# Centring the value weights on TensorE and reordering the opening of a fused attention and expert kernel

**Profile.** One profiled execution on the slowest core, in us unless ns is written; L12 is line 12 of the kernel. 1 busy time (PEld: TensorE's weight loads), 2 busy tenths in 40 slices (PEclk: granted clock), 3 DMA queues, 4 the chain that ended last, 5 costly groups with the idle time before them and its releaser, 6 DMA issues.

```text
span 549.4 us, 10539 instructions
## 1 busy us (share of the span) xinstructions
PE 521.5 (95%) x2633; PEld 433.8 (79%) x2633; DVE 465.3 (85%) x829; ACT 398.1 (72%) x682; POOL 93.8 (17%) x116
## 2 busy tenths in 40 slices
PE   3479999989999999999999999999999999999996
PEld 3367888868988888888888878888888878888884
DVE  5687989976647999999999998999999999999983
ACT  2576878862215888888888878888888878888885
POOL 6254870005214744000000020000000100000000
PEclk9698999999999999999999999999999999999999
DMA  9985875553545665555555555555555655555510
GB/s 247 212 239 146 223 173 129 125 125 107 155 129 136 174 179 134 134 134 124 129 129 132 123 151 125 130 134 129 125 124 130 171 123 125 125 130 134 115 55 23
DMA packets 62116, 76.71 MB, mean 140 GB/s; under 512 B 9152, under 2 KB 34512, under 8 KB 62096
## 3 DMA queue, kind: packets, MB, share of 16 engines
q1 hardware_dynamic: 56240, 67.79, 52.4%
q0 software_dynamic: 2176, 6.05, 3.6%
q10 hardware_dynamic: 3680, 2.63, 2.0%
HBM read 11.29 MB, written 4.72 MB: 29 GB/s over the span
## 4 chain that ended last, share of the span: by engine, by line
PE 87%; DVE 4%; ACT 3%; issue 2%; DMA 2%; SPq 1%; ACTq 1%; DVEq 0%
PE M L1027 10%; PE SC L1040 10%; PE OUT L1056 10%; PE OUT L1055 10%; PE OUT L1054 10%; PE SC L1041 10%; PE OUT L1082 9%; PE OUT L1106 2%; PE OUT L1105 2%; PE OUT L1107 2%; PE OUT L1171 2%; PE M L1171 2%; DVE negmax L840 1%; PE SC L1160 1%; DMA k_hl<-lo_made 1%
## 5 line engine op out<-in xcount | busy, mean ns | idle before, releaser
L686 ACT ACTIVATE probs<-SC 128x1024 f32<-128x1024 f32 x128 | 133.6, 1043 | 71.1 <-PE SC L1041 71.1
L848 DVE TENSOR_TENSOR p_lo<-probs,p_hi 128x1024 fp32r<-128x1024 f32 x128 | 156.7, 1225 | 26.2 <-ACT p_hi L695 25.9
L840 DVE TENSOR_REDUCE negmax<-M 128x1 f32<-128x512 f32 x256 | 164.2, 683 | 6.3 <-PE M L1027 2.6
L695 ACT ACTIVATE p_hi<-SC 128x1024 fp32r<-128x1024 f32 x128 | 134.7, 1052 | 0.1
L1040 PE MATMUL SC<-q_hh,k_hl 128*128 128x512 f32 x256 | 101.8, 398 | 1.8 <-DMA q_ml<-shift_rows 1.8
L1041 PE MATMUL SC<-q_ml,k_1h 128*128 128x512 f32 x256 | 101.0, 395 | 0.0
L1056 PE MATMUL OUT<-p_lo,xa_cur 128*128 128x512 f32 x252 | 100.5, 399 | 0.0
L1055 PE MATMUL OUT<-p_hi,xa_cur 128*128 128x512 f32 x252 | 100.4, 398 | 0.0
L1054 PE MATMUL OUT<-p_hi,xa_cur 128*128 128x512 f32 x252 | 100.3, 398 | 0.0
L1027 PE MATMUL M<-k_hl,q_hh 128*128 128x512 f32 x256 | 88.4, 424 | 10.1 <-DMA k_hl<-lo_made 6.7
L679 ACT ACTIVATE y_sb<-OUT,rden 128x128 f32<-128x128 f32 x256 | 80.6, 378 | 3.5 <-DVE rden L855 3.5
(11 more groups left out here) (168 smaller groups left out, 532.4 us busy)
## 6 DMA issues: line engine op xcount, KB each, us to landing
q_hh<-hi_made SPq DMA_DIRECT2D x124, 128.0 KB, 2.3
k_hl<-hi_made SPq DMA_DIRECT2D x62, 128.0 KB
k_hl<-lo_made SPq DMA_DIRECT2D x62, 128.0 KB
q_ml<-lo_made SPq DMA_DIRECT2D x62, 128.0 KB, 2.4
k_1h<-hi_made SPq DMA_DIRECT2D x62, 128.0 KB, 2.3
w_cur<-W SPq DMA_DIRECT2D x60, 128.0 KB
w_cur<-in_L_ffn_w SPq DMA_DIRECT2D x14, 256.0 KB, 2.9
xa_cur<-xa POOLq DMA_DIRECT2D x8, 256.0 KB, 3.3
```

The costliest lines, as they stand in the source:

```text
L686: act.activation(probs[half][:, :], SC[half][:, :], ACT.Exp, scale=SCALE)
L695: act.activation(p_hi[s.par][:, half * 2:half * 2 + 2, :].rearrange("p n t -> p (n t)"), SC[half][:, :], ACT.Exp, scale=SCALE).then_inc(p_ ...
L840: dve.tensor_reduce(negmax[:, j * 32:j * 32 + 1], M[j % 2], AX.X, ALU.max, negate=True).then_inc(max_ok, 1)
L848: dve.tensor_tensor(lo, probs[half][:, :], hi.bitcast(fp32), ALU.subtract).then_inc(p_lo_ok, 1)
```

**Starting point.**

| what | value |
|---|---|
| median of 3 runs | 551.34 us (549.33 to 551.36) |
| the profiled execution | 551.19 us, its span 549.4 us |
| PE (TensorE) busy | 521.5 us, 95% of the span |
| DVE (VectorE) busy | 465.3 us, 85% |
| ACT (ScalarE) busy | 398.1 us, 72% |
| POOL (GpSimd) busy | 93.8 us, 17% |
| chain that ended last | PE 87%, DVE 4%, ACT 3%, issue 2%, DMA 2% |

**Computes.**

```python
xn = layernorm(x)                                  # x: 4 batches x 512 tokens x 128
xq = einsum('btd,hrd->bthr', xn, Q)                # 16 heads, rank 64
xk = einsum('bud,hrd->buhr', xn, K)
attn = softmax(einsum('bthr,buhr->bthu', xq, xk) / sqrt(128))
a = einsum('bthu,bud,hde->bte', attn, xn, VO)      # VO: 16 x 128 x 128
gates = softmax(tokens @ wg)                       # 2048 tokens, 8 experts, top 1
# capacity 320 per expert; relu(rows @ w1 + b1) @ w2 + b2, scattered back times the gate
out = x + a + experts
```

**Patch.**

- **Centring.** Before, VO was loaded twice over DMA: once as it is, once as row 0 of each head broadcast to all 128 partitions (1 MB), and GpSimd subtracted. Now VO is loaded once into a raw buffer; TensorE multiplies it with a constant matrix "centre" (identity with -1 across row 0) in four fp32 products of 128x512, and ScalarE copies the four results to VOp.
- **Loads.** Q and K come in halves of 8 heads each; the first transposes wait for the first halves alone.
- **Projections.** Pair 3 of the first four projections moves up beside the other three, ahead of the maxima of head 0. Transposes of the second halves of Q and K go to other PSUM banks, and their low parts are made after the maxima of head 0.
- **First shift row.** SyncE issues it for head 0, not ScalarE.
- **Routing.** The VectorE chain of six operations in one place becomes four operations in steps 1 and 2, with two of the operations on GpSimd; the places product moves from before step 2 into step 3, and the gate reciprocal behind it.

```diff
-        WT = [OUT[1], OUT[0], M[0], M[1]]
+        WT = [OUT[1], OUT[0], SCbank[2], SCbank[3]]
+        first_proj = [OUT[1], SCbank[1], SCbank[0], OUT[0]]
+        VT = [M[0], M[1], OUT[1], SCbank[1]]
...
-                if b == 0:
-                    sp.dma_start(qk_raw[:, 0, :, :], Q.rearrange("(g two) r d -> (two r) g d", two=2)).then_inc(qk_raw_in, 16)
-                    sp.dma_start(qk_raw[:, 1, :, :], K.rearrange("(g two) r d -> (two r) g d", two=2)).then_inc(qk_raw_in, 16)
+                for g0, landed in ((0, qk_first_in), (4, qk_rest_in)) if b == 0 else ():
+                    for i, src in enumerate((Q, K)):
+                        sp.dma_start(qk_raw[:, i, g0:g0 + 4, :],
+                                     src.rearrange("(g two) r d -> (two r) g d", two=2)[:, g0:g0 + 4, :]).then_inc(landed, 16)
...
+            pool.tensor_copy(centre, ident[:, :]).then_inc(centre_ok, 1)
+            pool.wait_ge(centre_ok, 1)
+            pool.tensor_scalar(rows[1][0:1, 0, :], ident[0:1, :], -1.0, None, ALU.add).then_inc(centre_ok, 1)
...
-            pool.wait_ge(vo_in, 32)
-            pool.tensor_tensor(VOp[:, :, 0:D], VOp[:, :, 0:D], vo0[:, :, :], ALU.subtract).then_inc(vo_ok, 1)
...
+            pool.wait_ge(top_ok, 1)
+            pool.tensor_tensor(r3[:, 0, :, :], logits[:, :, :], over_e(r1[:, 0, :]), ALU.subtract).then_inc(gate_in_ok, 1)
+            pool.wait_ge(top_ok, 2)
+            pool.tensor_tensor(r3[:, 2, :, :], r3[:, 2, :, :], order[:, :].unsqueeze(1).to_broadcast([P, TILES, E]), ALU.mult)\
+                .then_inc(ordered_ok, 1)
...
-            act.dma_start(VOp[:, :, 0:D], VO.rearrange("h d e -> d h e")).then_inc(vo_in, 16)
-            act.dma_start(vo0[:, :, :], VO[:, 0:1, :].rearrange("h o e -> o h e").to_broadcast([D, H, D])).then_inc(vo_in, 16)
+            act.dma_start(vo_raw.rearrange("p (h e) -> p h e", h=H), VO.rearrange("h d e -> d h e")).then_inc(vo_in, 16)
...
                 if part == "scales":
+                    high_projection(0, -1, Step(0, 3))
                     w_high(2)
                     w_high(3)
+                    copy_values(0)
+                    copy_values(1)
+                    root(1, NT, TILES)
+
+                    act.activation(unused[:, :], ln[:, 0, 0:1], ACT.Exp)
+                    copy_values(2)
+                    copy_values(3)
                     act.wait_ge(wg_in, 16)
                     act.activation(wg_r[:, 0, :], wg_sb[:, :], ACT.Copy).then_inc(wg_hi_ok, 1)
-                    root(1, NT, TILES)
-
-                    act.activation(unused[:, :], ln[:, 0, 0:1], ACT.Exp)
...
-            statistics(1)
             w_low(0)
             w_low(1)
             low_tokens(0)
-            for b in range(2, B):
+            for b in range(1, B):
                 last = statistics(b)
...
                 if part == "scales":
+                    low_projection(0, -1, Step(0, 3))
                     moments(NT, TILES)
-                    w_low(2)
-                    w_low(3)
...
                 elif part == "tokens":
+                    w_low(2)
+                    w_low(3)
                     for b in range(1, B):
                         low_tokens(b)
...
+                elif part == "places":
                     dve.wait_ge(logits_read, 1)
-                    link(dve.tensor_reduce(r1[:, 0, :], logits[:, :, :], AX.X, ALU.max))
-                    dve.tensor_tensor(r3[:, 0, :, :], logits[:, :, :], over_e(r1[:, 0, :]), ALU.subtract).then_inc(gate_in_ok, 1)
-                    link(dve.tensor_tensor(r3[:, 2, :, :], logits[:, :, :], over_e(r1[:, 0, :]), ALU.is_equal))
-                    link(dve.tensor_tensor(r3[:, 2, :, :], r3[:, 2, :, :], order[:, :].unsqueeze(1).to_broadcast([P, TILES, E]), ALU.mult))
+                    dve.tensor_reduce(r1[:, 0, :], logits[:, :, :], AX.X, ALU.max).then_inc(top_ok, 1)
+                    dve.wait_ge(top_ok, 1)
+                    dve.tensor_tensor(r3[:, 2, :, :], logits[:, :, :], over_e(r1[:, 0, :]), ALU.is_equal).then_inc(top_ok, 1)
+                elif part == "gates":
+                    dve.wait_ge(ordered_ok, 1)
                     link(dve.tensor_reduce(r1[:, 1, :], r3[:, 2, :, :], AX.X, ALU.max))
                     dve.tensor_tensor(onehot[:, :, :], r3[:, 2, :, :], over_e(r1[:, 1, :]), ALU.is_equal).then_inc(onehot_ok, 1)
...
+            def centre_values(j):
+
+                if j >= 2:
+                    pe.wait_ge(lo_ok, j - 1)
+                pe.matmul(VT[j][:, 0:512], centre, vo_raw[:, j * 512:(j + 1) * 512], start=True, stop=True).then_inc(vo_made, 1)
...
-                            pe.wait_ge(w_ok, 4)
+                            pe.wait_ge(vo_copied, 2)
...
+                if isinstance(s.n, int) and s.n == 3:
+                    places()
...
             for part in steps(pe, one):
-                if part == "tokens":
-
-                    pe.wait_ge(lo_ok, 3)
-                    for b in range(1, B):
+                if part == "scales":
+                    project(Step(0, 3))
+                    pe.wait_ge(centre_ok, 2)
+                    pe.wait_ge(vo_in, 16)
+                    for j in range(4):
+                        centre_values(j)
+                elif part == "tokens":
+
+                    pe.wait_ge(lo_ok, 4)
+                    transpose_tokens(1)
+                    pe.wait_ge(w_ok, 4)
+                    for b in range(2, B):
                         transpose_tokens(b)
```

More of the change, by code:

```diff
@@ L113, in attention_and_experts @@
         halved = stats[:, :, 0:E // 2]
-        assert 8 * TILES <= D
+        assert 8 * TILES <= D and H * D == 4 * 512
+        centre = rows[1][:, 0, :]
         r1 = rows[0][:, 0, 0:8 * TILES].rearrange("p (i t) -> p i t", i=8)
@@ L126, in attention_and_experts @@
         hidden_buf = sb("hidden_buf", [P, max(2 * NF * CAP, H * D)])
-        vo0 = hidden_buf[:, 0:H * D].rearrange("p (h d) -> p h d", h=H)
+        vo_raw = hidden_buf[:, 0:H * D]
         hid = [hidden_buf[:, i * NF * CAP:(i + 1) * NF * CAP].rearrange("p (f c) -> p f c", f=NF) for i in range(2)]
@@ L147, in attention_and_experts @@
         SCbank = [SC[n // 2][:, (n % 2) * 512:(n % 2) * 512 + 512] for n in range(4)]
-        WT = [OUT[1], OUT[0], M[0], M[1]]
+        WT = [OUT[1], OUT[0], SCbank[2], SCbank[3]]
         XT = [SCbank[0], OUT[0], SCbank[2], SCbank[3]]
+        first_proj = [OUT[1], SCbank[1], SCbank[0], OUT[0]]
+        VT = [M[0], M[1], OUT[1], SCbank[1]]
         def proj_bank(s):
-            return SCbank[s.n + 1] if isinstance(s.n, int) and s.n < 3 else OUT[1][:, :]
+            return first_proj[s.n][:, :] if isinstance(s.n, int) and s.n < 4 else OUT[1][:, :]
         def values_bank(s):
@@ L175, in attention_and_experts @@
         w_ok = sem("w_ok")
+        centre_ok = sem("centre_ok")
+        vo_made = sem("vo_made")
+        vo_copied = sem("vo_copied")
         vo_ok = sem("vo_ok")
@@ L185, in attention_and_experts @@
         pool_step = sem("pool_step")
-        qk_raw_in = sem("qk_raw_in")
+        qk_first_in = sem("qk_first_in")
+        qk_rest_in = sem("qk_rest_in")
         pad_ok = sem("pad_ok")
@@ L198, in attention_and_experts @@
         gate_exp_ok = sem("gate_exp_ok")
+        top_ok = sem("top_ok")
+        ordered_ok = sem("ordered_ok")
         onehot_ok = sem("onehot_ok")
@@ L257, in real, with projected_here @@
                 return not isinstance(self.n, int) or 0 <= self.n < HEADS
+            def projected_here(self):
+                return self.real() and not (isinstance(self.n, int) and self.n == 3)
             def at_least(self, n):
@@ L274, in steps @@
             yield "places"
-            for k in range(2, 4):
-                one(0, k)
+            one(0, 2)
+            yield "gates"
+            one(0, 3)
             yield "weights"
@@ L375, in one @@
                         lay_out_queries(q, 0, q)
+                        sp.wait_ge(hi_ok, 2)
                         sp.wait_ge(lo_ok, 2)
@@ L399, in one @@
                         lay_out_keys(a3, 0, a4)
+                        lay_out_shift(s1)
                         lay_out_keys_again(a3, 0, a4)
@@ L495, in _ @@
                                base=0, pattern=[[-1, P]], channel_multiplier=1).then_inc(const_ok, 1)
+            pool.wait_ge(const_ok, 1)
+            pool.tensor_copy(centre, ident[:, :]).then_inc(centre_ok, 1)
+            pool.wait_ge(centre_ok, 1)
+            pool.tensor_scalar(rows[1][0:1, 0, :], ident[0:1, :], -1.0, None, ALU.add).then_inc(centre_ok, 1)
             pool.memset(ones[:, :], 1.0).then_inc(const_ok, 1)
@@ L510, in _ @@
                 pool.memset(k_1h[i][0:1, :].bitcast(fp32), 1.0).then_inc(pad_ok, 1)
+            pool.memset(VOp[:, :, D:D + 1], 0.0).then_inc(vo_ok, 1)
+            pool.wait_ge(vo_ok, 1)
+            pool.memset(VOp[0:1, :, D:D + 1], 1.0).then_inc(vo_ok, 1)
             def low_tokens(part, t0, t1):
@@ L566, in fold, with over_e @@
                     pool.wait_ge(signal, 1)
```

(99 more changed lines are left out.)

3 lines of the change are left out of this document (removed).

**Predicted.** TensorE was taken to bound the kernel, busy from 48 us on, so the gain was an earlier start of steady steps: 2 + 3 - 1 + 0.5 + 1 = 5.5 us, 551.3 - 5.5 = 545.8 us, range 541.5 to 549.8 us.

**Outcome.** Slower: a run takes 1.4% more time than it did.

The changed kernel takes 560.22 us (median of 4 runs, 558.52 to 561.27) where the kernel before takes 551.35 us (4 runs): a ratio of 1.0144 with a 95% interval of 1.0109 to 1.0179. It is slower by 8.9 us by the medians, 7.9 us by the ratio, where 5.5 us less had been forecast. The profiled execution of it has a span of 557.7 us.

The account below looks back on a forecast made before the run.

Parts of the forecast that it names:

- TensorE sets the time once the steady steps run, so the gain is how much sooner they begin.: Whole kernel: TensorE busy every microsecond from 48 us at full clock; the change acts on the opening, total gain 5.5 us.
- First projection about 2 us sooner.: Opening: with Q and K in halves, weights ready before tokens; first projection at about 11 us, not 13.21 us: 2 us.
- Layout of the first keys about 3 us faster.: Opening: low part's layout, taking 5.44 us to land, no longer stands behind VO's second load: about 3 us faster.
- One microsecond lost to ScalarE's copies of the centred blocks.: Opening: VectorE's scales wait for ScalarE, which first copies two centred blocks that wait for VO: 1 us lost.
- The four fp32 products fall in idle time.: Opening: the four fp32 products fall when TensorE waits anyway; no term in the sum.
- Pair 3's projection leaves the half-clock stretch, 0.5 us.: Opening, 20 to 27 us at half clock: pair 3's projection moves out of it, gaining about 0.5 us.
- whatever made the maxima earlier was taken to make the scores earlier: Opening: the 2 us from the projection and 3 us from the layout were counted as steady steps beginning sooner.
- the sum without routing: Opening: 2 us projection, 3 us layout, minus 1 us ScalarE copies, plus 0.5 us pair 3; routing's 1 us left out.
- Routing spread over three steps gives 1 us.: TensorE's 1.64 us wait for negmax at 40.56 us: spreading the routing takes most of it back, say 1 us.
- The way to a loss: Opening: VO late, fp32 products at half clock, ScalarE and maxima held: 552.5 us; chance of slower by over 0.5%: 0.05.
- A third part of it: Within the loss case: low parts of the second weights, on VectorE's busy stretch, cost a microsecond or so more.

Follow-up runs that it names:

- the repaired kernel: Changed kernel with zero fill early, first shift row on ScalarE, and GpSimd's subtraction held until VectorE made head 11's low parts: 550.03 us, ratio 0.9937 to the kernel before.

**Why the prediction was wrong.**

**Main cause.** The change made the opening itself shorter, and two small DMA orderings that came with it gave all of that back and 8 to 9 us more. First, the first shift row (2 KB, what the scores of head 0 wait for) moved from ScalarE into SyncE's program order behind the layouts of heads 2 and 3: it was made at 22.7 us, issued at 26.15 us, and the scores started at 30.66 us. With that row alone back on ScalarE the ratio to the kernel before fell from 1.0144 to 1.0017, some 7 us. With SyncE issuing it ahead of those layouts the ratio was 1.0014, so the place in the order is what counts. Second, GpSimd's 1280 KB zero fill moved from 33 to 50 us, because two routing operations that wait for VectorE were put ahead of it; head 3's row, issued at 52.91 us, then reached TensorE only at 59.13 us. With the fill alone put early the ratio was 1.0074; in the kernel before, the fill moved late and nothing else cost 6.2 us (ratio 1.0113). With both undone the ratio was 0.9986 (0.9962 to 1.001), so the two explain the whole loss.

**Step by step.**

- *TensorE sets the time once the steady steps run, so the gain is how much sooner they begin.* Right as a frame: from head 2 to head 6 a step takes 7.2 to 7.3 us in every kernel. But "begin" was read at head 0 alone. The first four steps have waits of their own, one more comes at head 7, and the step to head 9 takes 9 to 10 us in every kernel (9.27 us in the kernel before), so TensorE is not busy in every microsecond from 48 us on, as the prediction had it.
- *First projection about 2 us sooner.* It started at 11.96 us, not 13.21 us: 1.25 us, as VectorE's first normalisation itself started 0.9 us later than before (8.52 us, not 7.63 us). Little of it reached the layout of the first keys: the first products started 0.42 to 0.57 us apart, where before it was 0.23 to 0.31 us, and the low part's layout was issued at 16.45 us, not 16.74 us, 0.3 us sooner.
- *Layout of the first keys about 3 us faster.* Right in mechanism and size: it landed 2.3 us after its issue, not 5.4 us, 3.1 us faster. Together with the 0.3 us above, the first maxima started at 18.89 us, not 22.27 us: 3.4 us of the 5 us forecast for the two.
- *One microsecond lost to ScalarE's copies of the centred blocks.* It hardly showed: ScalarE's first two copies were done at 18.50 us, before the layout had landed, and VectorE's first maximum began at 19.79 us, 0.9 us behind TensorE's product, where before it was 0.8 us.
- *The four fp32 products fall in idle time.* Right, but only just: they started at 15.74 us and filled TensorE up to the first maxima at 18.89 us, while the layout that these need landed at about 18.75 us. The chain that ended last runs through the products there, and not through the layout.
- *Pair 3's projection leaves the half-clock stretch, 0.5 us.* Its three products took 0.63 us each at 25 us and 0.40 us each at 15 us; what that gave in the end was not measured by itself.
- *The step that failed: whatever made the maxima earlier was taken to make the scores earlier.* The forecast stopped at the layouts and never followed the row of maxima to TensorE. The change was described as SyncE issuing it, and in SyncE's program order it stands behind layouts of the next pair. Where 4.5 us (the sum without routing) were expected at the scores of head 0, they started 1.5 us later; with the row put back, the scores started at 25.89 us, 3.3 us ahead of the kernel before.
- *Routing spread over three steps gives 1 us.* This step failed too: it missed what the new waits of GpSimd hold up in program order, the zero fill. The two operations take 0.96 us of GpSimd; what they delayed cost four times that or more.
- *The way to a loss* was named as VO landing late and fp32 products at half clock. Neither happened: the products were not held up by VO, and TensorE was granted full clock at 14 to 20 us. A third part of it did happen, the low parts of the second weights in VectorE's busy stretch: TensorE waited 0.85 us for them up to 23.93 us, with the row put back on ScalarE as well. The clock did matter behind the waits: TensorE stood still for 4.1 us up to 30.66 us, and 27 to 34 us was granted 0.50, the level of 1.2 GHz; so was 38 to 44 us, behind the router's narrow products. Score products took 0.63 us there in place of 0.40 us. Behind the second wait 59 to 63 us was granted 0.50 as well. This is the likeliest reason why undoing one wait gave back more than its own length; it was not tried by itself. Executions of one kernel point the same way: with the fill alone put early, the one with a mean granted clock of 0.992 took 551.66 us, and three with 0.980 to 0.981 took 557.6 to 557.8 us.

**Where the rest of the gain went.** With both orderings undone the scores of head 2 started 5.6 us before those of the kernel before, the size of the forecast, but the time was the same within its interval (0.9962 to 1.001). About 1.6 us went at head 7: GpSimd's 1.31 us subtraction for the experts' weights, moved in time by the later scatter, met a two-operand VectorE subtraction, which took 2.83 us in place of 1.22 us. With GpSimd's operation held back until VectorE was at the maxima, that step took 7.18 us in place of 8.8 us, and the ratio to the kernel before was 0.9937 (0.9912 to 0.9962), though only 0.2 us of the 1.6 us show in the spans of the two profiled executions (548.8 and 548.6 us). The step from head 0 to head 1 takes 8.2 us with both undone, where the kernel before takes 7.2 us: the fill, now at 30.1 us, runs beside the layouts, and ScalarE waited 2.9 us for one that took 7.4 us to land. The step from head 1 to head 2 stays long, 9.5 us with both undone: TensorE works 0.58 us on the places product there and then waits 0.88 us for VectorE to copy it out of the PSUM bank that the maxima need (the timeline of that kernel):

```profile
60.36 0.74 PE L1099 MATMUL M<-k_hl,q_hh 128*128 128x512 f32 x2 [0.88 <-DVE logits L964]
```

The causes of these two steps are read from the trace and were not tried by themselves. The kernel before has its places product at 47.75 us, ahead of head 0's product with VO.

**What to carry to other kernels.**

Follow a small transfer all the way: when it moves to another issuer, list what stands ahead of it in that engine's program order, and when an engine gets a new wait, list all that it issues behind that wait. A bulk fill that nobody needs soon belongs where TensorE has work that needs no DMA, not a microsecond or two before a row on which everything waits. An earlier opening also moves every later meeting of engines, so compare the step times of both traces head by head and don't stop at the first. And look at the executions that were not profiled: where one kernel's times scatter, the trace of the quickest need not show what the others lost.

**What the runs showed of the hardware.**

- VectorE and GpSimd held each other up only in some pairs of operations. A VectorE subtraction with both inputs in SBUF took 2.83 us (five kernels: 2.81 to 2.83 us) where a GpSimd subtraction of 1.3 us began 0.4 us behind its start, against 1.22 us alone; a reduction from PSUM under the same operation kept its time, in the repaired kernel as in the kernel before:

```profile
80.00 1.29 POOL L604 TENSOR_TENSOR w_lo<-w_cur,w_hi 128x512 fp32r<-128x512 f32 x1
80.06 1.29 DVE L840 TENSOR_REDUCE negmax<-M 128x1 f32<-128x512 f32 x2
```

  The Trainium skill, "SBUF — State Buffer", section "Who interferes with whom", says that a VectorE instruction with two SBUF inputs contends with a GpSimd one that reads SBUF. The traces agree. The same page, in "SBUF: two separate sides", has the instruction that starts first keep the ports and the other wait; by the recorded starts VectorE was first (88.67 against 89.10 us) and yet VectorE's took longer while GpSimd's kept its 1.31 us. The measured order stands, with the reserve that spans on GpSimd are rough. Where GpSimd's began first (84.11 us, 1.30 us long, in the kernel before with the fill late), VectorE's, begun at 84.57 us, took 1.94 us.
- A DMA that ScalarE issued is recorded before work ahead of it in program order had started: with the first shift row back on ScalarE it went out at 22.07 us while three of the eight normalisations ahead of it are recorded from 22.32 us on. An issue at 24.3 us, behind them, had been expected.
- A 2 KB transfer issued 1.9 to 2.8 us into a 1280 KB fill reached TensorE 6.0 to 6.2 us after its issue in four kernels (the changed one, the one before with the fill late, and the two with the first shift row alone put early); in the kernel before, with the fill elsewhere, the same row's scores started 3.3 us after its issue, without a wait.
